# Six-stage decoder kernel: output and projection products of three attention stages in three fp32r passes, value products behind the first scores, and a reordered self-attention

**Profiler page.** One profiled execution on the slowest core, in us unless ns is written; L12 is line 12 of the kernel. 1 busy time (PEld: TensorE's weight loads), 2 busy tenths in 40 slices (PEclk: granted clock), 3 DMA queues, 4 the chain that ended last, 5 costly groups with the idle time before them and its releaser, 6 DMA issues. The chain is left out here.

```text
span 3606.6 us, 53878 instructions
## 1 busy us (share of the span) xinstructions
PE 3158.0 (88%) x17332; PEld 2118.4 (59%) x17332; DVE 2030.2 (56%) x4041; ACT 1737.8 (48%) x4658; POOL 1493.9 (41%) x1101
## 2 busy tenths in 40 slices
PE   8997999999999994465598998999898699969999
PEld 6674444444444442222277777777777577747777
DVE  4433666666666663888556666666656466542221
ACT  4333666666666664445444444444444366641111
POOL 2111555455554552111157667567667444410000
PEclk9998999999999997777699999999999799989999
DMA  2111000000000003111232232322322311031000
GB/s 82 35 58 36 9 21 12 23 12 15 20 12 23 12 9 122 35 35 44 68 108 94 89 110 86 117 94 70 115 83 74 106 49 49 25 142 35 35 23 12
DMA packets 76080, 198.23 MB, mean 55 GB/s; under 512 B 5792, under 2 KB 7328, under 8 KB 72736
## 3 DMA queue, kind: packets, MB, share of 16 engines
q1 hardware_dynamic: 75936, 196.27, 16.4%
HBM read 162.56 MB, written 33.69 MB: 54 GB/s over the span
## 5 line engine op out<-in xcount | busy, mean ns | idle before, releaser
L780 POOL TENSOR_TENSOR ma_probs<-ma_probs,ma_rsum 128x512 f32<-128x512 f32 x512 | 520.3, 1040 | 486.8 <-DVE ma_rsum L800 486.7
L1575 POOL TENSOR_TENSOR sb_terms<-sb_terms 128x1040 f32<-128x1040 f32 (+2 forms) x160 | 518.7, 3242 | 339.4 <-DVE sb_terms L1658 331.9
L794 DVE TENSOR_REDUCE ma_negmax<-ma_scores 128x1 f32<-128x512 f32 x512 | 327.2, 681 | 123.7 <-PE ma_scores L936 122.9
L861 ACT ACTIVATE ma_probs<-ma_scores,ma_negmax 128x512 f32<-128x512 f32 x512 | 347.7, 686 | 20.9 <-DVE ma_negmax L794 16.1
L945 PE MATMUL ma_work<-ma_ident,ma_probs 128*128 128x128 f32 x2048 | 308.2, 283 | 10.3 <-DVE ma_kT_low L808 7.0
L945 PEld LDWEIGHTS ma_work<-ma_ident,ma_probs 128*128 128x128 f32 x2048 | 216.3, 140 | 136.1 <-issue 112.5
L883 ACT COPY ma_probsT<-ma_work 128x512 f32<-128x512 f32 x256 | 149.9, 586 | 212.5 <-PE ma_work L945 212.4
L956 PE MATMUL ma_obank<-ma_probsT,ma_v 128*64 128x512 f32 x1024 | 247.7, 605 | 0.8 <-ACT ma_probsT L883 0.8
L1658 DVE TENSOR_SCALAR sb_terms<-sb_idx,sb_table 128x520 f32<-128x520 int32 x512 | 241.2, 540 | 0.0
L1732 ACT ACTIVATE sb_probs<-sb_ring,sb_negmax 128x128 f32<-128x128 f32 x256 | 90.5, 366 | 283.5 <-DVE sb_negmax L1633 283.5
L1615 DVE TENSOR_TENSOR sb_w_low<-sb_w_raw,sb_w_high 128x1536 fp32r<-128x1536 f32 x66 | 153.3, 2323 | 106.4 <-ACT sb_w_high L1720 106.4
(11 more groups left out here) (319 smaller groups left out, 7563.2 us busy)
## 6 DMA issues: line engine op xcount, KB each, us to landing
sb_w_raw<-in_sb_packs SPq DMA_DIRECT2D x66, 768.0 KB, 4.7
sb_wv_raw<-in_sb_w_quads SPq DMA_DIRECT2D x16, 1024.0 KB, 5.4
sb_idx<-in_tm_indices SPq DMA_DIRECT2D x32, 260.0 KB, 2.7
looked_up<-sb_found SPq DMA_DIRECT2D x32, 260.0 KB, 5.1
tm_row_low<-looked_up SPq DMA_DIRECT2D x5, 1040.0 KB, 12.1
sa_x<-in_x SPq DMA_DIRECT2D x4, 1024.0 KB, 9.2
sa_xres<-in_x SPq DMA_DIRECT2D x4, 1024.0 KB, 8.2
stream<-sa_y SPq DMA_DIRECT2D x4, 1024.0 KB, 5.3
```

What stands on the lines that cost most here:

```text
L780: pool.tensor_tensor(probs[:, r, :], probs[:, r, :], rsum[:, r:r + 1].broadcast_to([P, D]), ALU.mult).then_inc(probs_ready, 1)
L794: dve.tensor_reduce(negmax[:, u % KEPT:u % KEPT + 1], scores[u % RING][:, :], AX.X, ALU.max, negate=True).then_inc(negmax_ready, 1)
L861: act.activation(probs[:, r, :], scores[u % RING][:, :], ACT.Exp, bias=negmax[:, r:r + 1], accum_out=sums[:, r:r + 1]).then_inc(exps_ready, 1)
L1575: pool.tensor_tensor(out, left, right, ALU.add).then_inc(sums_made, 1)
```

**Starting point.**

- median of 3 runs: 3610.42 us (3604.84 to 3611.75)
- profiled execution, its span: 3608.54 us, 3606.6 us
- busy over the span: TensorE 88%, VectorE 56%, ScalarE 48%, GpSimd 41%
- mean granted TensorE clock: 0.934 of full speed
- 90:180 us (sa): busy of 90 us, granted clock: TensorE 87.90, VectorE 42.00, ScalarE 34.04, GpSimd 17.70; 0.98
- 810:900 us (ma): TensorE 88.58, VectorE 55.34, ScalarE 56.63, GpSimd 45.74; 1.00
- 1980:2070 us (sb): TensorE 82.99, VectorE 52.82, ScalarE 42.23, GpSimd 59.49; 0.96
- 2970:3060 us (gq): TensorE 85.35, VectorE 54.65, ScalarE 61.86, GpSimd 42.19; 0.94
- one of 512 GpSimd normalisations in ma (128x512): 1040 ns

**Computes.**

```python
# stage sa: causal, 16 heads of 32, sequence 128     (short_attention, E = 1)
qkv = einsum('bsd,od->bso', ln(x), w_project)
out = softmax(mask(q @ k.T / sqrt(32))) @ v
x = x + einsum('bsd,od->bso', out, w_out)
# stage ma: 8 heads of 64 over the model axis: 512 positions, 128 features  (model_axis_attention)
q, k, v = swap(ln(x)) @ W_q, *split(swap(ctx) @ W_kv)
x = x + swap(softmax(q * 64 ** -0.5 @ k.T) @ v @ W_out + b_out)
# stage bm: two ternary-weight products with GELU     (not touched)
# stage sb: causal, 16 heads of 128, sequence 128     (self_attention_128)
q, k, v = ln(x) @ Wqkv + bqkv
x = x + (softmax(mask(q @ k.T / sqrt(128))) @ v) @ Wout + bout
# stage gq: 32 query heads of 16 in 8 groups, keys and values from ctx     (short_attention, E = 2)
x = x + softmax(q @ k.T / 4) @ v @ Wfc.T + bfc
# stage tm: gated MLP whose weights are lut[idx], looked up during stage sb   (not touched)
```

**Change tried.** In sa and gq the output weight and the head outputs are split, and the output product runs in three passes; the head outputs leave PSUM through ScalarE (high) and then VectorE (low). The output weight is loaded once the first split weight frees its buffer, and split before the first group. The value products move behind the scores of the first two steps. In ma the projections and the output product run in three passes, with x, the context and the weights split; projections and the output product use a bank of their own, the transposes keep the other two; the transposes of a step's two units go as one group, and so do all value products of a pair of heads; scores come ahead of projections. In sb VectorE makes the table terms ahead of the low weight part, and in every fourth step, where the value projections lie, ahead of the query copy too; the application of the norm moves to ScalarE in two operations a tile; ScalarE takes the high weight part earlier.

```diff
  # short_attention
-        wo = st.sb("wo", [P, KD, D])
+        wo = split("wo", [P, KD, D])
...
+            sp.wait_ge(w_ready, 1)
+            sp.dma_start(w_raw[0][:, :, :], w_out_t.rearrange("(k p) n -> p k n", p=P)).then_inc(wo_in, 16)
...
+            dve.wait_ge(wo_high, 1)
+            dve.tensor_tensor(wo[1][:, :, :], w_raw[0][:, :, :], wo[0][:, :, :].bitcast(F32), ALU.subtract).then_inc(wo_ready, 1)
...
-                    dve.wait_ge(av_done, g * QUADS + (j + 1) * E)
-                    dve.tensor_copy(oT[:, :, j * P:(j + 1) * P],
-                                    obank[:, :].rearrange("p (c q) -> p c q", c=C)).then_inc(o_copied, 1)
+                    cols = slice(j * P, (j + 1) * P)
+                    dve.wait_ge(o_high, g * GB + (j + 1))
+                    dve.tensor_tensor(oT[1][:, :, cols], obank[:, :].rearrange("p (c q) -> p c q", c=C),
+                                      oT[0][:, :, cols].bitcast(F32), ALU.subtract).then_inc(o_copied, 1)
...
-                for p in range(-1, STEPS + 3):
+                if E == 1:
+                    invert_sums(0)
+                    row_max(2)
+                    row_max(3)
+                    invert_sums(1)
+                    for j in range(GB):
+                        value_out(j)
+                else:
+                    value_out(0)
+                    invert_sums(0)
+                    value_out(1)
+                    row_max(2)
+                    invert_sums(1)
+                    value_out(2)
+                    row_max(3)
+                    value_out(3)
+                for p in range(STEPS + 3):
...
+            act.wait_ge(wo_in, 16)
+            act.copy(wo[0][:, :, :], w_raw[0][:, :, :]).then_inc(wo_high, 1)
...
+                def heads_out(j):
+                    act.wait_ge(av_done, g * QUADS + (j + 1) * E)
+                    act.copy(oT[0][:, :, j * P:(j + 1) * P],
+                             obank[:, :].rearrange("p (c q) -> p c q", c=C)).then_inc(o_high, 1)
...
-                for j in range(GB):
+                def value_product(j):
...
-                    for k in range(KD):
-                        ins = pe.matmul(ybank[:, :], oT[:, k, j * P:(j + 1) * P], wo[:, k, :], start=k == 0, stop=k == KD - 1)
+                    if j == 0:
+                        pe.wait_ge(wo_ready, 1)
+                    pairs = [pair for k in range(KD) for pair in parts(cut(oT, ALL, k, slice(j * P, (j + 1) * P)), cut(wo, ALL, k, ALL))]
+                    for i, (a, b) in enumerate(pairs):
+                        ins = pe.matmul(ybank[:, :], a, b, start=i == 0, stop=i == len(pairs) - 1)
...
                 for p in range(LOOK):
                     score(p)
+                for j in range(GB):
+                    value_product(j)
...
  # model_axis_attention
-    EXTRAS = {3: [("V", 0), ("V", 1)], 4: [("V", 2), ("V", 3)], 5: [("Q", 0)], 7: [("K", 0)], 8: [("Q", 1)],
-              9: [("K", 1)], 12: [("Q", 2)], 13: [("K", 2)], 14: [("Q", 3)], 15: [("K", 3)]}
+    EXTRAS = {2: ("V", 0), 3: ("V", 1), 4: ("V", 2), 5: ("V", 3), 7: ("Q", 0), 8: ("K", 0), 9: ("Q", 1),
+              10: ("K", 1), 11: ("Q", 2), 12: ("K", 2), 13: ("Q", 3), 14: ("K", 3)}
+    OUT_STEP = 6
+    PARTS = ((0, 0), (0, 1), (1, 0))
...
+            def pair_low(b, m):
+                dve.wait_ge(o_high, b * PAIRS + (m + 1))
+                dve.tensor_tensor(oT[1][:, m, :], obank[:, :], oT[0][:, m, :].bitcast(F32), ALU.subtract).then_inc(o_copied, 1)
+
+            def xn_low(n):
+                dve.wait_ge(xn_high, n + 1)
+                dve.tensor_tensor(xn_s[1][:, :], xn[:, 0, :], xn_s[0].bitcast(F32)[:, :], ALU.subtract).then_inc(xn_split_ready, 1)
+
+            def ctx_low(n):
+                dve.wait_ge(c_high, n + 1)
+                dve.tensor_tensor(c_split[1][:, :], c_s[:, :], c_split[0].bitcast(F32)[:, :], ALU.subtract).then_inc(c_ready, 1)
...
-                    for key in extras(s, last):
-                        if key[0] != "V":
-                            low_part((b, last, key))
                     if s + 1 < STEPS or not last:
                         inverse_sum(b, 2 * s + 2)
+                    if s + LOOK < STEPS or not last:
+                        row_max(b, 2 * s + 4)
+                    if s + 1 < STEPS or not last:
                         inverse_sum(b, 2 * s + 3)
                     if s + LOOK < STEPS or not last:
-                        row_max(b, 2 * s + 4)
                         row_max(b, 2 * s + 5)
-                    probs_out((b, last, ("PT", 2 * s + 1)))
...
+                    key = extra(s, last)
+                    if key is not None and key[0] != "V":
+                        low_part(b, key)
+                    probs_out(b, 2 * s + 1)
+                    if s % T == 3 and not (first and s == 3):
+                        pair_low(b if s > 3 else b - 1, (s // T - 1) % PAIRS)
+                    if s == XN_STEP and not last:
+                        xn_low(b + 1)
+                    if s == CTX_STEP and not last:
+                        ctx_low(b + 1)
...
+            def project(b, key):
...
                 cols = slice(n * P, (n + 1) * P)
-                if kind == "Q":
-                    ins = pe.matmul(bank[:, :], wq_s[:, cols], xn[:, 0, :], start=True, stop=True)
...
-                ins.then_inc(work_done, 1)
+                for i, (wp, ip) in enumerate(PARTS):
+                    if kind == "Q":
+                        ins = pe.matmul(bank[:, :], wq_s[wp][:, cols], xn_s[ip][:, :], start=i == 0, stop=i == 2)
+                    elif kind == "K":
+                        ins = pe.matmul(bank[:, :], wkv_s[wp][:, cols], c_split[ip][:, :], start=i == 0, stop=i == 2)
+                    else:
+                        ins = pe.matmul(bank[:, :], c_split[ip][:, cols], wkv_s[wp][:, HEADS * DH:2 * HEADS * DH],
+                                        start=i == 0, stop=i == 2)
+                ins.then_inc(first_done if b is None else e_done, 1)
...
+            def transpose_probs(b, s):
+                pe.wait_ge(probs_ready, b * U + (2 * s + 2))
+                for e in range(2):
+                    pe.wait_ge(t_copied[e], b * STEPS + (s + 1))
+                for e in range(2):
+                    for m in range(T):
+                        ins = pe.transpose(work[e][:, m * P:(m + 1) * P], probs[:, (2 * s + e) % KEPT, m * P:(m + 1) * P], ident[:, :])
+                    ins.then_inc(t_done, 1)
+
+            def attend(b, m):
+                for e in range(2):
+                    pe.wait_ge(t_copied[e], b * STEPS + ((m + 1) * T + 1))
+                pe.wait_ge(o_copied, b * PAIRS + (m + 1))
+                if m == 0:
+                    pe.wait_ge(e_free, b * len(order) + (T + 1))
+                for t in range(T):
                     for e in range(2):
                         ins = pe.matmul(obank[e * DH:(e + 1) * DH, :], v[:, t, 2 * m + e, :], probsT[m % 2][e][:, t, :],
                                         start=t == 0, stop=t == T - 1)
-                if half == 1:
-                    ins.then_inc(av_done, 1)
-
-            def output(b):
+                ins.then_inc(av_done, 1)
...
-                    ins = pe.matmul(y_bank[:, :], wo[:, m, :], oT[:, m, :], start=m == 0, stop=m == PAIRS - 1)
+                    for i, (wp, op) in enumerate(PARTS):
+                        ins = pe.matmul(ebank[:, :], wo[wp][:, m, :], oT[op][:, m, :],
+                                        start=m == 0 and i == 0, stop=m == PAIRS - 1 and i == 2)
...
                 for s in range(STEPS):
-                    for key in extras(s, last):
+                    if s + LOOK < STEPS or not last:
+                        if s + LOOK >= STEPS:
+                            pe.wait_ge(e_free, b * len(order) + (order.index(("K", 0)) + 2))
+                        score(b, s + LOOK)
+                    key = extra(s, last)
+                    if key is not None:
                         if key == ("Q", 0):
-                            pe.wait_ge(xn_ready, b + 2)
+                            pe.wait_ge(xn_split_ready, b + 2)
+                            pe.wait_ge(y_ready, b + 1)
                         if key == ("K", 0):
-                            pe.wait_ge(ctx_in, (b + 2) * 16)
-                        project((b, last, key))
-                    if s + LOOK < STEPS or not last:
-                        if s + LOOK == STEPS:
-                            copied(pe, (b, last, ("K", 0)))
-                        score(b, s + LOOK)
-                    for e in range(2):
-                        transpose_probs((b, last, ("PT", 2 * s + e)))
-                    if s % T in (1, 2) and not (first and s < T):
+                            pe.wait_ge(c_ready, b + 2)
+                        project(b, key)
+                    if s == OUT_STEP and not first:
+                        output(b - 1, b * len(order) + (T + 1))
+                    transpose_probs(b, s)
```

(168 more changed lines are left out.)

145 lines of the change are left out of this document (76 added, 69 removed).

**Forecast.** The prediction took TensorE to bound every part the diff touches. Its terms, 70 + 20 + 24 + 8 - 8 + 30, gave 144 us of gain and a forecast of 3,466 us, between 3,405 and 3,535.

**Effect.** Change in run time: -0.14%.

The changed kernel takes 3609.78 us (median of 20 runs, 3605.64 to 3614.41), the kernel before 3614.17 us on the same chip: a ratio of 0.9986 (95% interval 0.9980 to 0.9992). The forecast was 3,466 us, so 144 us of gain were expected and 4 us came.

What follows compares the result with a forecast made beforehand.

Steps and rivals of the forecast that it cites:

- ma: three passes, merged groups: In ma, three fp32r passes save 2.6 us per batch and merging another 2 us; some 70 us over 16 batches.
- sb: table terms moved: In sb, table terms under the value products recover half of TensorE's 59.6 us wait for low head outputs: 30 us.
- sa, gq: value products behind the scores: Value products hide most of the first-probability wait and half-clock stretch in gq, 24 us; a shorter wait in sa, 8 us.
- sa, gq: three-pass output, late weight: Output products save about 0.7 us in 32 tiles, some 20 us; loading the output weight later gives back about 8 us.
- which have room: In ma, the added splits go to ScalarE and VectorE, said to have room; no cost for them in the sum.
- The other side named: In ma, TensorE starves 0.8 us for GpSimd in 12 of 16 steps per batch: 154 us, giving about 3,620 us.
- merging: In ma, merging lone projections, split transposes and value products avoids drains, saving another 2 us per batch.

**Why the prediction was wrong.**

The main cause is one instruction's place in ScalarE's order. In the two short attentions (sa, gq) the change takes the copy of the head outputs out of PSUM from VectorE and gives its high part to ScalarE, ahead of the step's exponentials. ScalarE works its program in order, so it sits until the value products of the same step end (2.84 us in a row of the trace), and the exponentials come late; TensorE, whose next scores need the banks that these free, stands for up to 3.51 us and resumes at half clock. With that copy put behind the exponentials, and nothing else altered, the kernel took 3472.34 us instead of 3609.78. With that copy alone put into the kernel before, it took 3774.08 us in one run, instead of 3613.14 (median of seven runs of the kernel before, taken with the experiments).

The Trainium skill, "PSUM — Partial Sum Buffer", section "Engine vs sequencer instructions", says that ScalarE's queue is strictly first in, first out; the trace agrees: the first exponential starts 0.49 us after the copy that waited, though its scores and row maxima were there before (the maxima end at 2922.50 us, the copy starts at 2925.82).

Term by term, from the stage lengths in the traces:

| term of the sum | forecast | measured | from |
|---|---|---|---|
| ma: three passes, merged groups | 70 us gained | 81.1 us gained | 1052.1 to 971.0 us |
| sb: table terms moved | 30 gained | 17.0 gained | 1036.1 to 1019.1 |
| sa, gq: value products behind the scores | 8 + 24 gained | 12.6 + 18.5 = 31.1 gained | both with the copy behind the exponentials: sa 333.6 to 321.0, gq 363.4 to 344.9 |
| sa, gq: three-pass output, late weight | 20 less 8 gained | 6.5 + 2.3 = 8.8 gained | kernel before against the one with the copy behind the exponentials and the value products in their old place: sa 340.1 to 333.6, gq 365.7 to 363.4 |
| sa, gq: head copy on ScalarE ahead of the exponentials | not in the sum | 138.7 lost | copy behind against ahead: sa 321.0 to 391.4, gq 344.9 to 413.2 |

- **The step that failed** is what the text passed over. It took TensorE to be the bound wherever the change reaches, priced the output products of the short attentions by TensorE's passes alone (20 us gained), and of the evacuation it said only, for ma, that the added splits go to ScalarE and VectorE, "which have room". Room is an average (ScalarE was 62 of 90 us busy in gq before). After the change TensorE is busy for 330.8 of gq's 413.2 us, where it was 327.3 of 365.7. The price was not the copy's 0.58 us but its wait: the copy's place costs 138.7 us, a term that was missing from the sum, and it cancels the rest (138.0 gained).
- **The other side named** was a stall too, but in ma: TensorE starving for GpSimd's normalisations, 154 us, with a time of about 3,620. That time lies near the measured 3609.78 us by luck, for another reason: in ma TensorE waits 16.6 us in all for GpSimd's normalised probabilities, and ma became 81.1 us shorter.
- **The gains** came out within 13 us each, 138.0 us in all against 144; that the sums are so near is in part luck, since ma gave 11 us more, sb 13 less, gq's value products 5.5 less and sa's 4.6 more. With the copy behind the exponentials the kernel is 140.8 us faster than before (3613.14 to 3472.34), so the total was right for that order of ScalarE, and wrong for the order in the diff.
- **In ma** the prediction put 0.16 us on every product and 2 us a batch on merging, for which it gave no row. In the traces a projection of queries or keys that stands alone takes 1.06 us to the next start before (713.01 to 714.07) and 0.80 after, two of values 1.91 and then 1.60, the output product 3.44 and 2.90. By these rows the products give an estimated 3.2 us of the 5.1 measured a batch, against 2.6 of 4.6 forecast.
- **The output products of sa and gq** take 3.53 us before (2879.64 to 2883.17 in gq) and 2.98 with the copy behind the exponentials (2841.04 to 2844.02), an estimated 17.6 us in 32 tiles. Of this 8.8 are left; the other 9 stand where the forecast put 8 us for the later weight load, but no run tells what they are.
- **Where the 138.7 us are.** With the copy ahead TensorE waits 50.8 us in gq and 46.1 in sa for exponentials and copied probabilities; with it behind, 11.4 and 2.0. That is about 84 us of standing. The other 55 are work at a lower clock: TensorE's busy time for the same instructions of the two stages is 651.1 us with the copy ahead and 592.6 with it behind, and the granted mean is 0.91 and 0.88 of full speed in sa and gq against 0.99 and 0.97. The split is worked out from the waits; no run took the clock's part away by itself. The Trainium skill, "TensorE: Matmul & The Clock Gate", section "Part 1: The HAM clock gate", says that the array's clock is gated to half when the engine has been idle; the trace agrees, with eight transposes in 1.97 us at a granted clock of 0.52 behind a wait of 3.51 us, and in 1.09 us at 1.00 ahead of it.
- **sb** gave 13 us less than forecast. The prediction wanted half of the 59.6 us wait for the low half of the head outputs back. That wait went to 8.1 us, more than hoped, but TensorE now waits 25.4 us for the low half of the weights, which VectorE makes behind the table terms, and 29.2 us instead of 11.3 for the low half of the next group's inputs. VectorE's time for the same 512 table operations rose from 241.2 to 362.6 us. The order of VectorE is the likely cause of the new waits; no run isolates it.

**What to carry to other kernels.**

Before an evacuation moves to another engine, write down what stands behind it in that engine's order and when its wait ends: a copy that waits for this step's products must not stand ahead of work that the next step's products need. A gap on TensorE can cost more than its length, when the matmuls behind it run at half rate; here about 84 us of gaps came with about 55 us of slower work. When a large change ends in no change, compare stage by stage: the gain and the loss were both there, 98 and 99 us, and moving one copy undid the loss.

**What the runs showed of the hardware.**

The 512 table operations of VectorE in sb have the same median in both traces (479 and 482 ns), but the longest went from 1541 to 2697 ns and their busy time from 241.2 to 362.6 us, while GpSimd's additions on the same tables rose from 645.8 to 707.1 us in all (the 160 on the terms from 518.7 to 616.5, the 64 others fell from 127.1 to 90.6). The Trainium skill, "SBUF — State Buffer", section "Who interferes with whom", says that VectorE, in its modes with two ports, and GpSimd hold a shared port in turn, each for a whole instruction; that the long ones are such waits is likely, and no run here isolates it.
